# Late gated network of a four-layer gated Flamingo block: combining weights spread by four transfers instead of one, and a group's steps moved

## The chip, the cores and the metric

The kernel runs on the 8 cores of one Trainium2 chip, each with its own eighth of the batch for the late layers. The time is the device time of the slowest core in microseconds (us), the median of several runs.

## The reference, cut to what matters

Eight stages, each a residual on x (64 x 128 x 128): four cross attentions to a context of 77 tokens and four feed-forward networks, each behind a layer norm and scaled by tanh of a gate. The change touches the sixth stage (ffn2, the "gated network") and the ends of the fifth and the seventh (attention 2 and 3) ahead of a feed-forward network.

```python
def _L2_ffn_ref(x, Wg, Wu, Wd, Wr, temperature):
    weights = _routing_weights(x, Wr, temperature)      # B,T,E with E = 8
    gate = jnp.einsum('btd,edi->beti', x, Wg)
    up = jnp.einsum('btd,edi->beti', x, Wu)
    h = jax.nn.silu(gate) * up
    e_out = jnp.einsum('beti,eid->betd', h, Wd)
    return jnp.einsum('bte,betd->btd', weights, e_out)

x = x + jnp.tanh(g_xattn[2]) * _L2_xattn_ref(_layernorm(x), ctx, ctx, fside, mask, ...)
x = x + jnp.tanh(g_ffn[2]) * _L2_ffn_ref(_layernorm(x), ...)
x = x + jnp.tanh(g_xattn[3]) * _L3_xattn_ref(_layernorm(x), ctx, ctx, mask, ...)
x = x + jnp.tanh(g_ffn[3]) * _L3_ffn_ref(_layernorm(x), ...)      # 8 experts, top 2
```

`_routing_weights` takes a sigmoid of the router's logits, the distance to a centre, exponentials of it, a zone, and a fallback to the two best experts, and normalises.

## The kernel before, in words

Up to and with ffn1 every core computes what it needs of all 16 groups; the late stages (class `Late`, L2485) work on the core's own two groups, A and B, of four batch entries (512 tokens) each. Each engine's program is written out by hand, and semaphores order the engines; so the order within an engine is the order of the calls in `Late.pe`, `act`, `pool`, `dve` and `sync`.

An attention of the late part runs A's eight halves (`first_half`) and then B's (`second_half`). Half i of B goes so: TensorE makes the scores of half i + 2 (L783), VectorE adds the mask (L912), takes the maximum (L920) and subtracts it (L922), ScalarE exponentiates (L837), VectorE sums (L927) and inverts (L930), GpSimd weighs (L869, attention 2 alone) and normalises (L878), TensorE turns (L792, L797), ScalarE copies the turned half (L844), and TensorE attends after every second half (L809). Between B's halves stand A's output (L817, L936, L861), A's layer norm for the next network (`stats` L225 and L230, `ln_rstd` L236 and L238, `apply` L244), A's transposes and router product (`pe_prepare` steps 0 and 1, L252 and L1057 in ffn2), A's parts (the high and low parts of xn for products in three pieces, L1269 and L1271) and A's routing.

ffn2 has eight chunks for each group, one an expert. For chunk c TensorE makes gate and up products (`pe_up`, L1068 to L1070), ScalarE the silu (L1146), VectorE the product of silu and up (`dve_hidden`, L1283), GpSimd multiplies it by the token's combining weight for this expert (`pool_weigh`, L1173), and TensorE adds the down product (`pe_down`, L1090), two chunks behind the up product. The weights must stand in every partition, so: VectorE's routing ends with the comb (L1262), TensorE transposes it (`pe_prepare` step 2, L1063), ScalarE copies it to combT (L1140, 8 x 512), SyncE writes that to a DRAM scratch (`sync_out`, L1017), waits, and reads it back with every partition getting all eight rows (`sync_in`, L1027), 16 KB a partition, 2 MB. GpSimd waits for it at chunk 0. A's spread goes to the space of ffn2's raw weights, B's to that of attention's turned halves. Banks of PSUM: gates and ups take six, the down sum one, and one (`MISC`) serves transposes, router products, combs and the attention's output in turn.

Group B's preparation for ffn2 stands between A's chunks: transposes and router product at chunks 4 and 5, the score at 5, distance at 5, zone at 6, fallback at 7, the weights (the last routing step, which gives the comb) and the comb's transposes at B's own chunks 0 and 1. Each function that ScalarE changes to costs a table load of its own line in the profile (sigmoid L1130, exp L1132, silu L1146).

ffn3 (`MoeRelu`) needs, before its first product (L2371), the parts of A (L2456, L2458) and the low pieces of its weights (`pool_low`, L2414, four pieces on GpSimd in halves 4 to 7 of attention 3).

`Late.sync` before:

```python
        f.sync_out(sp, A)
        sp.wait_ge(f.s["high_w"], 4)
        f.sync_in(sp, A)
        f.sync_out(sp, B)
        sp.wait_ge(a.s["pv"], (l.w2.G0 + 2) * T)
        f.sync_in(sp, B)
```

## Time and profile before

| | us |
|---|---|
| median of 3 runs (lowest to highest) | 2037.93 (2034.54 to 2137.22) |
| the profiled execution's own time | 2035.95 |
| its span, slowest core (the others 2017.2 to 2032.0) | 2034.0 |
| TensorE busy | 1874.5 |
| VectorE busy | 1345.6 |
| ScalarE busy | 1109.7 |
| GpSimd busy | 648.2 |
| mean granted clock of the slowest core | 0.963 |

PE is TensorE, DVE VectorE, ACT ScalarE, POOL GpSimd, SPq the DMA issues of SyncE. Times in rows are us from the span's start.

### The profile page before, as it was taken

The page shows a single profiled execution, that of the slowest core. Times are in us where ns is not written, and L with a number is a line of the kernel's source. Part 1 is how long each engine was busy: PE and PEld are TensorE (multiplying, and loading weights), DVE is VectorE, ACT ScalarE, POOL GpSimd, SP SyncE. Part 2 cuts the span into 40 slices and gives each one's busy share as a digit, 9 for nine tenths or more (in the row PEclk, how much of TensorE's full clock was granted, in tenths as well). Part 3 has the DMA queues.
Part 4 walks back from the last instruction along what each step waited for, and adds up shares of the span by engine and source line. Part 5 has one row for each costly group of instructions (what it writes and reads, how often), then busy time and mean ns, then how long its engine had stood idle before and what let it go on. Part 6 is the DMA issues. An engine that isn't in the chain of part 4 may idle for free.

```text
span 2034.0 us, 48817 instructions; the slowest of 8 cores (2017.2 to 2034.0 us)
## 1 busy us (share of the span) xinstructions
PE 1874.5 (92%) x19894; PEld 1464.1 (72%) x19894; DVE 1345.6 (66%) x3611; ACT 1109.7 (55%) x1661; POOL 648.2 (32%) x654
## 2 busy tenths in 40 slices
PE   5999999959999999799999999999998878768899
PEld 3666666748888888577777777777776346556798
DVE  3777777556665663667777766676775688647753
ACT  2555555433434442577777777777775653423421
POOL 3222222105555554323333333333332116434400
PEclk9999999869999999899999999999999898988999
DMA  7000000025445542000000000000000000121000
GB/s 208 9 9 9 9 9 9 3 66 122 90 85 106 105 86 48 7 5 5 5 5 5 8 5 5 5 5 5 2 1 1 21 25 1 43 84 42 2 2 11
DMA packets 32165, 64.59 MB, mean 32 GB/s; under 512 B 5369, under 2 KB 10088, under 8 KB 31176
## 3 DMA queue, kind: packets, MB, share of 16 engines
q1 hardware_dynamic: 30848, 61.11, 12.5%
q8 instruction: 159, 2.61, 0.5%
q10 hardware_dynamic: 1096, 0.37, 0.1%
q14 instruction: 62, 0.51, 0.1%
HBM read 60.39 MB, written 1.08 MB: 30 GB/s over the span
## 4 chain that ended last, share of the span: by engine, by line
PE 64%; DVE 7%; issue 4%; ACT 2%; POOL 1%; DMA 1%; DVEq 0%; SPq 0%; POOLq 0%; ACTq 0%
PE psum L1090 7%; PE psum L1560 6%; PE psum L1512 5%; PE psum L1514 4%; PE psum L1513 4%; PE psum L1068 3%; PE psum L1070 3%; PE psum L1069 3%; PE psum L1526 3%; PE psum L1541 3%; PE psum L1586 3%; PE psum L2382 3%; PE psum L1550 3%; PE psum L2138 3%; PE psum L1593 2%
## 5 line engine op out<-in xcount | busy, mean ns | idle before, releaser
L1817 POOL TENSOR_TENSOR sb_arena<-sb_arena 128x1024 f32<-128x1024 f32 x64 | 122.0, 1906 | 440.7 <-DVE sb_arena L1901 440.7
L1173 POOL TENSOR_TENSOR sb_arena<-sb_arena 128x512 f32<-128x512 f32 x128 | 165.1, 1300 | 175.3 <-DVE sb_arena L1283 121.0
L1889 DVE TENSOR_REDUCE sb_arena<-sb_arena 77x16 f32<-77x1024 f32 (+1 forms) x128 | 154.2, 1205 | 70.0 <-ACT sb_arena L1678 49.7
L1283 DVE TENSOR_TENSOR sb_arena<-sb_arena,psum 128x512 f32<-128x512 f32 x144 | 97.6, 685 | 142.4 <-PE psum L1070 90.6
L1512 PE MATMUL psum<-sb_rounded 128*77 128x512 f32 (+1 forms) x384 | 182.3, 475 | 3.9 <-DVE sb_rounded L1882 3.9
L541 ACT ACTIVATE sb_arena<-psum 77x1024 f32<-77x1024 f32 x128 | 130.8, 1023 | 92.2 <-PE psum L428 92.2
L1146 ACT ACTIVATE sb_arena<-psum 128x512 f32<-128x512 f32 x144 | 86.2, 598 | 167.8 <-PE psum L1070 164.7
L1090 PEld LDWEIGHTS psum<-sb_f_down,sb_arena 128*128 128x128 f32 x1152 | 150.2, 192 | 17.2 <-POOL sb_arena L1173 6.5
L1090 PE MATMUL psum<-sb_f_down,sb_arena 128*128 128x128 f32 x1152 | 153.0, 276 | 3.1 <-POOL sb_arena L1173 3.0
L236 POOL TENSOR_TENSOR sb_ln_ve<-sb_ln_mom,sb_eps 128x4 f32<-128x4 f32 x72 | 20.5, 284 | 424.6 <-DVE sb_ln_mom L230 424.6
L1513 PE MATMUL psum<-sb_rounded 128*77 128x512 f32 (+1 forms) x384 | 151.8, 395 | 0.0
L1514 PE MATMUL psum<-sb_rounded 128*77 128x512 f32 (+1 forms) x384 | 151.8, 395 | 0.0
L1068 PE MATMUL psum<-sb_rounded 128*128 128x512 f32 x320 | 141.7, 443 | 0.0
L1560 PEld LDWEIGHTS psum<-sb_arena 128*128 128x128 f32 x1024 | 121.4, 191 | 14.2 <-issue 10.4
L1070 PE MATMUL psum<-sb_rounded 128*128 128x512 f32 x320 | 127.9, 400 | 0.0
L1560 PE MATMUL psum<-sb_arena 128*128 128x128 f32 x1024 | 126.7, 277 | 1.2 <-ACT sb_arena L1700 1.2
L1069 PE MATMUL psum<-sb_rounded 128*128 128x512 f32 x320 | 127.3, 398 | 0.0
L626 DVE TENSOR_REDUCE sb_arena<-psum 128x8 f32<-128x616 f32 x128 | 101.3, 792 | 32.0 <-PE psum L408 32.0
L408 PE MATMUL psum<-sb_arena 32*128 32x308 f32 x512 | 103.7, 480 | 5.4 <-DVE sb_arena L626 5.4
L244 DVE TENSOR_SCALAR sb_arena<-sb_x,sb_ln_mom,sb_ln_rstd 128x128 f32<-128x128 f32 x228 | 89.2, 452 | 14.9 <-POOL sb_ln_rstd L238 14.9
L1909 DVE TENSOR_TENSOR sb_arena<-psum,sb_arena 77x1024 f32<-77x1024 f32 x64 | 78.1, 1221 | 24.6 <-PE psum L1514 19.6
L1512 PEld LDWEIGHTS psum<-sb_rounded 128*77 128x77 f32 (+1 forms) x384 | 61.5, 160 | 40.8 <-issue 19.4
(315 smaller groups left out, 4570.1 us busy)
## 6 DMA issues: line engine op xcount, KB each, us to landing
sb_arena<-f_spread SPq DMA_DIRECT2D x32, 1024.0 KB
sb_arena<-in_ctx_T_dram SPq DMA_DIRECT2D x16, 154.0 KB, 2.2
sb_arena<-in_ctx_tok_dram SPq DMA_DIRECT2D x16, 154.0 KB
sb_x<-in_x_dram SPq DMA_DIRECT2D x2, 1216.0 KB, 17.0
sb_x_wide<-f_spread SPq DMA_DIRECT2D x1, 2048.0 KB
sb_arena<-f_spread SPq DMA_DIRECT2D x1, 2048.0 KB
sb_x_wide<-in_f_w_dram SPq DMA_DIRECT2D x1, 2048.0 KB, 15.7
sb_x<-in_f_w_dram SPq DMA_DIRECT2D x4, 512.0 KB, 6.9
```

The lines of the kernel that those rows point to most:

```text
L541: act.activation(a.pT[m % 2][:, 2 * hf:2 * hf + 2, :], k.psum[0:S, a.ST[2 * hf]:a.ST[2 * hf] + 2, :], ACT.Exp).then_inc(s["exp"], 1)
L1068: pe.matmul(out, high, f.xh[g.u], start=True, stop=False)
L1069: pe.matmul(out, high, f.xl[g.u], start=False, stop=False)
L1070: return pe.matmul(out, low, f.xh[g.u], start=False, stop=True)
L1090: last = pe.matmul(k.bank(f.Y)[:, t * P:(t + 1) * P], f.h[c % f.ring][:, t * P:(t + 1) * P], w.down[:, c, :], start=(c == 0 and t == 0), s ...
L1173: pool.tensor_tensor(f.h[c % f.ring], f.prod[c % 2], f.spread[g.u][:, c, :], ALU.mult).then_inc(s["h"], 1)
L1512: pe.matmul(bank, high[:, own], w_high[:, cols], start=True, stop=False)
L1513: pe.matmul(bank, high[:, own], w_low[:, cols], start=False, stop=False)
L1514: last = pe.matmul(bank, low[:, own], w_high[:, cols], start=False, stop=True)
L1560: last = pe.matmul(k.bank(f.O)[:, b * P:(b + 1) * P], f.qts[:, p, :], f.ms[:, p, :], start=(p == 0), stop=(p == f.pairs - 1))
L1817: pool.tensor_tensor(q, q, f.inv[1].unsqueeze(2).broadcast_to([P, HEADS, f.hd]), ALU.mult).then_inc(s["qn"], 1)
L1889: dve.tensor_reduce(f.ss[j][0:n], f.sq[j][0:n].rearrange("p (h d) -> p h d", h=HEADS), AX, ALU.add).then_inc(s["ss" + e], 1)
```

## The change

The late gated network reads its combining weights back by four DMAs of two experts each, and GpSimd waits for each at chunks 0, 2, 4 and 6. The first goes on the old semaphore, the others on three semaphores that nothing uses any more at that time. Ahead of B's transfers SyncE waits until A's chunk 6 is weighed (so all of A's transfers have landed). In the second half of both late attentions A's steps for the next network stand one half batch earlier, and A's output is taken ahead of half 4's mask. TensorE's transposes of A's comb stand before up(A,1). Group B's steps stand two chunks earlier (transposes 4 to 2, router and score 5 to 3, distance 5 to 3, zone 6 to 4, fallback 7 to 5, weights B's 0 to A's 6, the comb's transposes B's 1 to A's 7).

```diff
@@ -1379,6 +1379,26 @@
 
     def pair(f, g, c):
         return f.PAIRS[g.n][c]
+
+    def sync_in(f, sp, g):
+
+        through = f.w.spread[g.u].rearrange("(i c) t -> i (c t)", i=len(f.arrivals))
+        n = f.w.routed // len(f.arrivals)
+        for i, (sem, _) in enumerate(f.arrivals):
+            out = f.spread[g.u][:, i * n:(i + 1) * n, :].rearrange("p c t -> p (c t)")
+            sp.dma_start(out, through[i].partition_broadcast(P)).then_inc(sem, 16)
+
+    def pool_weigh(f, pool, g, c):
+        s, m = f.s, f.chunk(g, c)
+        n = f.w.routed // len(f.arrivals)
+        if c == 0:
+            pool.wait_ge(s["spread"], f.spread_in(g))
+        elif c % n == 0:
+            sem, done = f.arrivals[c // n]
+            pool.wait_ge(sem, done + 16 * (g.n + 1))
+        pool.wait_ge(s["prod"], m + 1)
+        wait(pool, s["down"], m - f.ring + 1)
+        pool.tensor_tensor(f.h[c % f.ring], f.prod[c % 2], f.spread[g.u][:, c, :], ALU.mult).then_inc(s["h"], 1)
 
     def since(f, g, c):
 
@@ -2499,6 +2519,8 @@
         l.combT = k.two(TILE, parts=gated.w.E)
         assert moe.E == gated.w.E
         gated.buffers(l, place, attention.pT_all)
+        gated.arrivals = [(gated.s["spread"], 0), (attention.side_in[0], 32), (attention.side_in[1], 16),
+                          (attention.ctx_in[1], 16 * (k.NG // 2))]
         moe.buffers(l, gated.work)
 
     def dead(l, words):
@@ -2519,6 +2541,7 @@
         f.sync_in(sp, A)
         f.sync_out(sp, B)
         sp.wait_ge(a.s["pv"], (l.w2.G0 + 2) * T)
+        sp.wait_ge(f.s["h"], f.W0 + f.w.routed - 1)
         f.sync_in(sp, B)
         sp.wait_ge(f.s["h"], f.W0 + f.w.routed)
         sp.dma_start(e.w2, k.A["f3_w2"]).then_inc(k.s_w["f3_w2"], 16)
@@ -2568,10 +2591,10 @@
                 if i == 1:
                     pe.wait_ge(s["qT"], w.G0 + 2)
                     a.pe_output(pe, w, A)
-                elif i == 5:
+                elif i == 4:
                     pe.wait_ge(s["yt"], w.G0 + 1)
                     prepare(pe, A, 0)
-                elif i == 6:
+                elif i == 5:
                     prepare(pe, A, 1)
 
         k.begin(pe, w2.stage)
@@ -2592,29 +2615,29 @@
         pe.wait_ge(f.s["high_w"], 4)
         f.pe_up(pe, A, 0)
         a.pe_attend(pe, w2, B, T - 1)
+        f.pe_prepare(pe, A, 2)
         pe.wait_ge(s["biased"], n + 8)
         f.pe_up(pe, A, 1)
-        f.pe_prepare(pe, A, 2)
         pe.wait_ge(f.s["combT"], f.G0 + 1)
         a.pe_output(pe, w2, B)
         pe.wait_ge(s["pT"], 2 * (n + 8))
         for c in range(2, 8):
             f.pe_up(pe, A, c)
             f.pe_down(pe, A, c - 2)
-            if c == 4:
+            if c == 2:
                 pe.wait_ge(s["yt"], w2.G0 + 2)
                 f.pe_prepare(pe, B, 0)
-            elif c == 5:
+            elif c == 3:
                 f.pe_prepare(pe, B, 1)
+            elif c == 7:
+                f.pe_prepare(pe, B, 2)
         for c in range(8):
             f.pe_up(pe, B, c)
             if c < 2:
                 f.pe_down(pe, A, c + 6)
             else:
                 f.pe_down(pe, B, c - 2)
-            if c == 1:
-                f.pe_prepare(pe, B, 2)
-            elif c == 3:
+            if c == 3:
                 pe.wait_ge(f.s["combT"], f.G0 + 2)
                 a.pe_keys(pe, w3, A)
             elif c == 4:
@@ -2695,9 +2718,9 @@
                     a.act_exps(act, w, B, i + 2)
                 if i < e.PIECES and w is w3:
                     e.act_high(act, i)
-                if i == 5:
+                if i == 4:
                     copy_x(act, A)
-                elif i == 6:
+                elif i == 5:
                     last(act, A)
 
         k.begin(act, w2.stage)
@@ -2715,17 +2738,16 @@
             f.act_silu(act, A, c)
             if c == 0:
                 a.act_copy_att(act, w2, B)
-            elif c == 1:
                 f.act_copy_comb(act, A)
-            elif c == 4:
+            elif c == 2:
                 f.act_copy_x(act, B)
-            elif c == 5:
+            elif c == 3:
                 f.act_score(act, B)
+            elif c == 7:
+                f.act_copy_comb(act, B)
         for c in range(8):
             f.act_silu(act, B, c)
-            if c == 1:
-                f.act_copy_comb(act, B)
-            elif c == 3:
+            if c == 3:
                 a.act_keys(act, w3, A)
             elif c == 4:
                 a.act_copy_x(act, w3, A)
@@ -2775,15 +2797,15 @@
 
         def second_half(w, stage):
             for i in range(8):
+                if i == 2:
+                    a.pool_add_output(pool, w, A)
                 if i < 7:
                     a.pool_normalise(pool, w, B, i + 1)
+                if i == 2:
+                    k.ln_rstd(pool, A, k.ln_first(stage))
                 if w.fside and i < 6:
                     a.pool_weight_probs(pool, w, B, i + 2)
-                if i == 2:
-                    a.pool_add_output(pool, w, A)
-                elif i == 3:
-                    k.ln_rstd(pool, A, k.ln_first(stage))
-                elif i >= 4 and w is w3:
+                if i >= 4 and w is w3:
                     e.pool_low(pool, i - 4)
 
         pool.wait_ge(l.quant.s["scale_x"], 5)
@@ -2858,6 +2880,8 @@
 
         def second_half(w, stage, parts, route):
             for i in range(8):
+                if i == 2:
+                    a.dve_output(dve, w, A)
                 if i < 6:
                     a.dve_mask_scores(dve, w, B, i + 2)
                 if i < 7:
@@ -2865,27 +2889,29 @@
                 if i < 6:
                     a.dve_softmax(dve, w, B, i + 2)
                 if i == 2:
-                    a.dve_output(dve, w, A)
+                    stats(A, stage, a.s["added"], w.G0 + 1)
                 elif i == 3:
-                    stats(A, stage, a.s["added"], w.G0 + 1)
-                elif i == 4:
                     apply(A, stage)
-                elif i == 6:
+                elif i == 5:
                     parts(dve, A)
                     route(0)
+                elif i == 6:
+                    route(1)
                 elif i == 7:
-                    route(1)
+                    route(2)
 
         def route_gated(step):
             if step == 0:
                 f.dve_route_distance(dve, A)
+            elif step == 1:
+                f.dve_route_zone(dve, A)
             else:
-                f.dve_route_zone(dve, A)
                 f.dve_route_fallback(dve, A)
                 f.dve_route_weights(dve, A)
 
         def route_moe(step):
-            e.dve_route(dve, A, step)
+            if step < 2:
+                e.dve_route(dve, A, step)
 
         k.begin(dve, w2.stage)
         k.ln_stats(dve, A, k.ln_first(w2.stage))
@@ -2907,18 +2933,18 @@
         apply(B, f.w.stage)
         for c in range(2, 8):
             f.dve_hidden(dve, A, c)
-            if c == 5:
+            if c == 3:
                 f.dve_parts(dve, B)
                 f.dve_route_distance(dve, B)
+            elif c == 4:
+                f.dve_route_zone(dve, B)
+            elif c == 5:
+                f.dve_route_fallback(dve, B)
             elif c == 6:
-                f.dve_route_zone(dve, B)
-            elif c == 7:
-                f.dve_route_fallback(dve, B)
+                f.dve_route_weights(dve, B)
         for c in range(8):
             f.dve_hidden(dve, B, c)
-            if c == 0:
-                f.dve_route_weights(dve, B)
-            elif c == 1:
+            if c == 1:
                 f.dve_residual(dve, A)
                 stats(A, w3.stage, f.s["added"], f.G0 + 1)
             elif c == 2:
```

## Rows read from the trace of the kernel before

**Rows 1.** The page, part 1: busy time (share of the span) and instructions.
```profile
PE 1874.5 (92%) x19894; PEld 1464.1 (72%) x19894; DVE 1345.6 (66%) x3611; ACT 1109.7 (55%) x1661; POOL 648.2 (32%) x654
```

**Rows 2.** The chain that ended last, 1560 to 2034 us: start, length, what.
```profile
1772.70 5.25 issue
...
1800.26 16.76 issue
```

**Rows 3.** The timeline, 1720 to 1820 us: start, length, engine, line, tiles, idle before.
```profile
1755.69 0.80 DVE L927 TENSOR_REDUCE sb_arena<-sb_arena 128x8 f32<-128x616 f32 x1 [0.78 <-ACT sb_arena L837]
...
1760.47 0.19 DVE L1236 TENSOR_TENSOR sb_arena<-sb_arena 128x32 f32<-128x32 f32 x1 [0.81 <-ACT sb_arena L1133]
...
1765.24 0.19 DVE L1262 TENSOR_TENSOR sb_arena<-sb_arena 128x32 f32<-128x32 f32 x1
...
1771.68 1.03 POOL L238 TENSOR_TENSOR sb_ln_rstd<-sb_ln_ve,sb_minus_half 128x4 f32<-128x4 f32 x1
1772.81 1.11 DVE L244 TENSOR_SCALAR sb_arena<-sb_x,sb_ln_mom,sb_ln_rstd 128x128 f32<-128x128 f32 x4 [1.49 <-POOL sb_ln_rstd L238]
1778.00 3.71 POOL L1173 TENSOR_TENSOR sb_x<-sb_x,sb_x_wide 128x512 f32<-128x512 f32 x3 [5.29 <-DMA sb_x_wide<-f_spread]
...
1779.40 2.05 PE L1090 MATMUL psum<-sb_f_down,sb_x 128*128 128x128 f32 x8 [10.09 <-POOL sb_x L1173]
...
1803.09 0.19 DVE L1262 TENSOR_TENSOR sb_arena<-sb_arena 128x32 f32<-128x32 f32 x1
...
1817.06 2.49 POOL L1173 TENSOR_TENSOR sb_x<-sb_x,sb_arena 128x512 f32<-128x512 f32 x2 [16.80 <-DMA sb_arena<-f_spread]
...
1818.47 2.04 PE L1090 MATMUL psum<-sb_f_down,sb_x 128*128 128x128 f32 x8 [11.80 <-POOL sb_x L1173]
```

**Rows 4.** The timeline of SyncE, 1740 to 1850 us.
```profile
1766.73 0.29 SPq L1017 DMA_DIRECT2D f_spread<-sb_arena  x1
1768.29 0.33 SPq L1027 DMA_DIRECT2D sb_x_wide<-f_spread  x1
1805.00 0.28 SPq L1017 DMA_DIRECT2D f_spread<-sb_arena  x1
1806.55 0.32 SPq L1027 DMA_DIRECT2D sb_arena<-f_spread  x1
```

**Rows 5.** DMA issues of the span: count, KB each, median us to landing.
```profile
sb_x<-in_f_w_dram SPq DMA_DIRECT2D x4, 512.0 KB, 6.9
...
sb_x_wide<-in_f_gate_dram SPq DMA_DIRECT2D x1, 512.0 KB, 4.0
```

**Rows 6.** Windows: length, busy of PE, PEld, DVE, ACT, POOL, granted clock, DMA share, GB/s.
```profile
1770.00:1772.00 2.00, 0.00 (x0) 0.00 (x0) 1.25 (x9) 0.00 (x0) 0.52 (x2) 1.00 0.98 287
1772.00:1774.00 2.00, 0.00 (x0) 0.00 (x0) 1.11 (x4) 0.00 (x0) 0.70 (x1) 0.53 1.03 328
...
1818.00:1822.00 4.00, 3.53 (x12) 3.19 (x13) 1.79 (x2) 0.17 (x1) 3.92 (x5) 0.50 0.82 332
1822.00:1826.00 4.00, 4.00 (x21) 3.40 (x20) 1.58 (x5) 1.54 (x3) 1.32 (x2) 0.84 0.00 0
...
1780.00:1800.00 20.00, 18.57 (x109) 15.98 (x108) 10.13 (x33) 9.16 (x14) 7.95 (x7) 0.94 0.00 1
...
1844.00:1846.00 2.00, 0.55 (x3) 0.55 (x4) 1.97 (x5) 0.00 (x0) 1.42 (x2) 0.50 1.01 414
```

**Rows 7.** The timeline of ScalarE's silus, 1782 to 1788 us.
```profile
1782.65 0.60 ACT L1146 ACTIVATE sb_x<-psum 128x512 f32<-128x512 f32 x1 [13.40 <-PE psum L1070]
...
1787.65 0.60 ACT L1146 ACTIVATE sb_x<-psum 128x512 f32<-128x512 f32 x1
```

**Rows 8.** The timeline, 1903 to 1919 us, attention 3's end.
```profile
1903.12 3.19 DVE L244 TENSOR_SCALAR sb_arena<-sb_x,sb_ln_mom,sb_ln_rstd 128x128 f32<-128x128 f32 x4
...
1913.49 5.16 POOL L2414 TENSOR_TENSOR sb_rounded<-sb_x,sb_rounded 128x1024 fp32r<-128x1024 f32 x2
...
1918.76 0.65 PE L2371 MATMUL psum<-sb_rounded 128*128 128x512 f32 x1 [4.03 <-issue]
```

## The prediction

> **What bounds the kernel now.** The page of the profile comes first: TensorE is busy 92% of the span [rows 1], so over most of the kernel only its own work counts, and a change pays where TensorE stands still. The chain of waits is read next, over the last 470 us. It holds two long pieces in which no engine of it works, 5.25 us before 1778.00 and 16.76 us before 1817.06 [rows 2]; both end with GpSimd's first weighing (L1173) of a group of the late gated network. The timeline names the cause: GpSimd waited for the DMA out of f_spread, and TensorE, which needs the weighed chunk for its down product, stood 10.09 us and 11.80 us [rows 3]. SyncE's timeline splits the wait: 16 KB out at 1766.73, the 2 MB spread issued at 1768.29 (so the way out took 1.6), first weighing at 1778.00, 9.7 us after the issue; for group B 1805.00, 1806.55, 1817.06, so 10.5 us [rows 3, 4]. The stages before (up to 1660 us) are untouched, and the last one, the mixture of experts, is TensorE's own work once it has started.
>
> **Part 1, the second half of a batch of attention 2 (ffn2's steps one half batch earlier).** VectorE sets this stretch: it has two idle pieces only, 0.78 us before the sum of half 7 and 0.81 us in the routing, where it waits for ScalarE's exponentials [rows 3]. The new order moves the same instructions before each other; none goes. I walk it: the parts and the distance now stand between the softmax and the sum of half 7, and cover the first wait; that sum stands between distance and zone, and covers the second. So the comb is ready 0.8 to 1.6 us earlier than 1765.43, not the 4 us of a half batch. Against it ScalarE's score, with its table loads, now stands ahead of the copies of the turned halves 6 and 7, so the last attend and the copy of the attention come about 1.5 us later, just beside the comb's transposes, which no longer wait for up(A,1). Bounds 2 us earlier (both waits gone) and 2 us later (ScalarE's order rules); I take 0.6 us earlier: the out DMA at 1766.1.
>
> **Part 2, four transfers for group A.** One transfer of 512 KB is not in the trace in this form. Nearest rows: the load of the gate weights, also 512 KB, landed 4.0 us after its issue; the four loads of 512 KB behind each other have a median of 6.9 [rows 5]. From the inside: the big spread kept the DMA engines busy from about 1770 (a share of 0.98 and 287 GB/s in 1770 to 1772 [rows 6]), so 1.7 us after the issue, and took 9.7 in all; with 1.0 at the end, 7.0 is movement, of which a quarter is 1.75: 1.7 + 1.75 + 1.0 = 4.4 us. Bounds 4.0 and 9.7 (all four land together); I take 4.4, near the gate load. Smaller rows don't throttle it: in 1844 to 1846, when the four loads with 4 KB a partition ran, 414 GB/s went through [rows 6]. So: out 1766.1, issue 1767.7, first quarter 1772.1. What is late next is GpSimd itself: it must do B's add and rstd first, which ended at 1771.68 + 1.03 = 1772.7 [rows 3] and end 0.6 earlier, 1772.1: no further gain below that. First weighing T0 = 1772.1 instead of 1778.00: **5.9 us less**. Later quarters come 1.75 us apart, and chunk 2 is weighed 2.5 us after chunk 0, chunks 4 and 6 long after: the three new waits on GpSimd are met, cost nothing, and would cost the difference if a quarter came over 2.5 us behind the first. SyncE issues four DMAs instead of one, some 0.5 us each, with nothing else queued there.
> VectorE's apply of B (1.11 us alone) now falls beside the weighings; the same four instructions took 3.19 us beside GpSimd's work in attention 3 [rows 8]. TensorE's transposes of B stand behind it. Bounds 0 and 2.1; I take **1 us more**.
>
> **Part 3, group B's steps two chunks earlier.** In the run before, the silu of A's chunk 3 starts at 1782.65, of chunk 5 at 1787.65 [rows 7], and behind it stands the score with its table loads. The score moves from behind chunk 5 to behind chunk 3: 5.0 us earlier, less about 1 us as B's transposes and router products now stand ahead of it in the same chunks. From there to the comb the same three hidden products and the same routing stand in VectorE's line as before. So the comb, ready at 1803.09 + 0.19 = 1803.3 (25.3 us behind the first weighing) [rows 3], comes 21.4 us behind T0. Then transposes, copy and out as before: 3.2 us until the spread is issued (1803.3 to 1806.55), and 4.4 instead of 10.5 us to the first quarter: 21.4 + 3.2 + 4.4 = 29.0 against 39.06: **10.0 us less**. The new wait on SyncE, for the weighing of A's chunk 6, is met at about T0 + 21.4, ahead of the issue at 24.6; behind it stand only B's transfers and the load of ffn3's second weights, needed 100 us later. If the comb came earlier still, that wait would hold B at T0 + 21.4. TensorE by then has up(B,0) to up(B,2) and A's last two down products to do, until about T0 + 28.6, so of its stall of 11.80 us some 2 stay. Bounds 5 (comb not earlier, quarter at 5.5) and 12 us less (stall gone).
>
> **Part 4, the clock.** The granted clock fell from 1.00 to 0.53 while TensorE was idle (1770 to 1774) and was 0.50 in 1818 to 1822 behind B's stall, 0.84 in 1822 to 1826 [rows 6]: some 5 us at 1.2 instead of 2.4 GHz, of which half is lost, 2.7. With a stall of 2 us the clock may hold. Bounds 0 and 2.7; I take **1 us less**. A's stall keeps about 5 us, and its slow restart.
>
> **Part 5, the second half of attention 3 (the same reordering ahead of ffn3).** The experts start with TensorE's first product at 1918.76, behind GpSimd's last two low pieces (1913.49, 5.16 us), which stand behind the normalising of half 7 [rows 8], and that behind VectorE's sum of half 7. Ahead of this sum VectorE now does parts and the first routing step, in the trace 2.4 and some 2.5 us without GpSimd's interference; 0.8 of it fell idle before, and 2.1 comes back as the apply no longer meets a low piece (3.19 to 1.11). 2.4 + 2.5 - 0.8 - 2.1 = **2 us more**. Bounds: 0 (GpSimd idle anyway) and 6.5, if the parts stand behind a low piece, 2.5 to 3 us, and the routing too.
>
> **Sum.** -5.9 + 1.0 - 10.0 - 1.0 + 2.0 = -13.9 us. The profiled execution took 2035.95 us (span 2034.0 and 1.95 around it); 2035.95 - 13.9 = **2022 us**. The median of the runs shown is 2037.93, 2 us above the profiled one. All eight cores show the same two waits, so the slowest gains like the rest.
>
> **A rule against it.** The issue-to-weighing time of 9.7 us for 2 MB [rows 3, 4] can be laid beside the Trainium skill, DMA: Bandwidth & Descriptors, sections Anatomy of one DMA and Rules for kernel authors: join small transfers into large ones, as each pays about 2.0 us besides its bytes at 436 GB/s. By that formula (stated for GpSimd-issued copies) an estimate is 6.8 us for the whole, 3.2 for a quarter, and 12.8 for four one behind the other. The sum by it would have T0 still held by GpSimd at 1772.1, and B at -11.2 instead of -10.0, so 2021 us; the penalty on the last quarter, 3 us over this trace's whole, is met by the 16 us that pass until chunk 6.
>
> **The rivals.**
> (a) *The quarters land together.* The four rings of packets are served alike and nothing is weighed before some 10 us. Then A gains 0.6, B 4, minus 2 in attention 3, and 1 for the apply is not paid: 2035.95 - 2.6 = 2033 us. Against it: four landings together behind issues 0.6 apart would have a median above 8 us, and the trace has 6.9 [rows 5].
> (b) *The experts start late.* Part 5 at its upper bound, 6.5: 2026.5 us. For it: VectorE's small instructions did stand behind GpSimd's pieces there.
> (c) *Slower: the clock stays low.* The place is the sixteen chunks. In 1780 to 1800 TensorE is busy 18.57 of 20 us at a clock of 0.94 [rows 6]; at 1.2 GHz that work fills up to twice the time. Should shorter gaps spread over the chunks (a wait at each quarter, the comb's wait at chunk 7) leave the clock at 0.5 through both groups, some 43 us, up to 37 us are added and 14 gained: near 2059 us; from some 15 us of these chunks at the low clock, which now pass at the high one, it is slower than before. Against it: in A's chunks before, gaps of 2 us stood and the clock was 0.94.
> (d) *More than forecast.* B's stall goes wholly, the clock holds, attention 3 costs nothing: -5.9 + 1 - 12 - 2.7 = -19.6: 2016 us.
>
> **How the numbers follow.** The forecast's own case, terms near the values taken: 0.62. (d) 0.10, (b) 0.10, (a) 0.10, (c) 0.04, what I have not seen 0.04. The range takes the forecast, (b) and (d) with their bounds: **2014 to 2030 us**, 0.82 less something for the unseen. 2% is 41 us, about what a measurement of this kernel can tell from no change: no case but the end of (c) reaches it. Faster by over 2%: 0.01; within 2%: 0.98; slower by over 2%: 0.01.
>
> **What would show it.** After the change: GpSimd's first weighing of A 5 to 6 us after the first of four issues or less, TensorE's wait before A's first down product near 5 us, before B's 0 to 4; three waits of GpSimd on quarters near zero; out DMA of A within 2 us of 1766, of B near 1795; TensorE's first product of the experts near 1905 (1918.76 less 13.9). Wrong would be: the first weighing 9 us behind its issue, a stall at chunk 2, 4 or 6, B's out DMA as far from A's as now (38.3 us), or a granted clock near 0.5 through the chunks.

## The result and the profile after

The changed kernel takes 2030.74 us (median of 20 runs, 2024.67 to 2249.02), the kernel before 2040.58 (20 runs) beside it on one chip; the ratio is 0.9954, with a 95% interval of 0.9932 to 0.9976: 9 us less, 5 to 14. Forecast were 13.9 us less, 2022 (2014 to 2030); 2030.74 stands just outside. The direction was right, the size too large. Executions in a slower state (up to 2257 us) are in both medians, not in the ratio.

The page of the changed kernel, parts 1, 4 and 6:

```profile
PE 1897.3 (93%) x19894; PEld 1479.0 (73%) x19894; DVE 1341.8 (66%) x3611; ACT 1110.7 (55%) x1661; POOL 647.7 (32%) x654
...
PE 66%; DVE 6%; issue 3%; ACT 2%; POOL 1%; DMA 1%; DVEq 0%; SPq 0%; POOLq 0%; ACTq 0%
...
sb_x_wide<-f_spread SPq DMA_DIRECT2D x4, 512.0 KB, 8.3
sb_arena<-f_spread SPq DMA_DIRECT2D x4, 512.0 KB, 8.6
```

The same instructions as before [rows 1]. The span of this execution, 2037.7 us, is 3.7 longer than the span before; yet from GpSimd's first low piece of ffn2's gate weights (L1421) to the store of A the slowest core has 252.0 us instead of 261.2. That piece starts at 1733.9 us instead of 1721.0: 12.9 us were lost ahead of it, where no instruction is changed; why stays open. So stretches are compared below, not spans.

The chain of waits, core 3:

```profile
1788.72 1.14 issue
1789.89 1.27 POOL sb_x L1401
1791.30 2.05 PE psum L1090 x8
...
1813.93 7.34 issue
1821.32 1.27 POOL sb_x L1401
1822.72 1.67 PE psum L1090 x8
```

The pieces of 5.25 and 16.76 us [rows 2] are now 1.14 and 7.34 us; the weighing is L1401 here. SyncE's timeline:

```profile
1782.30 0.29 SPq L1017 DMA_DIRECT2D f_spread<-sb_arena  x1
1783.86 2.57 SPq L1389 DMA_DIRECT2D sb_x_wide<-f_spread  x4
1813.27 0.28 SPq L1017 DMA_DIRECT2D f_spread<-sb_arena  x1
1814.82 2.76 SPq L1389 DMA_DIRECT2D sb_arena<-f_spread  x4
```

From the first of four issues to the weighing A now has 6.0 us and B 6.5, instead of 9.7 and 10.5 [rows 3, 4], and B's way out comes 31.0 us behind A's instead of 38.3. The timeline of core 3 around it:

```profile
1749.71 0.69 DVE L936 TENSOR_TENSOR sb_arena<-psum,sb_a_bo 128x512 f32<-128x512 f32 x1 [1.11 <-PE psum L817]
...
1772.45 0.18 DVE L1223 TENSOR_SCALAR sb_arena<-sb_arena 128x32 f32<-128x32 f32 x1 [1.32 <-ACT sb_arena L1130]
1774.61 2.29 PE L792 MATMUL psum<-sb_ident 128*128 128x128 f32 x12 [1.39 <-ACT sb_arena L844]
1779.78 0.19 DVE L1262 TENSOR_TENSOR sb_arena<-sb_arena 128x32 f32<-128x32 f32 x1
1781.05 0.60 PE L1063 MATMUL psum<-sb_ident,sb_arena 128*8 128x128 f32 x4
...
1787.69 1.03 POOL L238 TENSOR_TENSOR sb_ln_rstd<-sb_ln_ve,sb_minus_half 128x4 f32<-128x4 f32 x1
1789.89 3.72 POOL L1401 TENSOR_TENSOR sb_x<-sb_x,sb_x_wide 128x512 f32<-128x512 f32 x3 [1.18 <-DMA sb_x_wide<-f_spread]
1791.30 2.05 PE L1090 MATMUL psum<-sb_f_down,sb_x 128*128 128x128 f32 x8 [5.99 <-POOL sb_x L1401]
...
1812.02 0.60 PE L1063 MATMUL psum<-sb_ident,sb_arena 128*8 128x128 f32 x4 [2.59 <-DVE sb_arena L1262]
...
1821.32 2.49 POOL L1401 TENSOR_TENSOR sb_x<-sb_x,sb_arena 128x512 f32<-128x512 f32 x2 [7.38 <-DMA sb_arena<-f_spread]
1822.72 1.67 PE L1090 MATMUL psum<-sb_f_down,sb_x 128*128 128x128 f32 x8 [2.57 <-POOL sb_x L1401]
```

VectorE's waits of 0.78 and 0.81 us [rows 3] are gone, and two others, 1.11 and 1.32, stand in its line ahead of the comb. TensorE's transposes of A's comb start 1.27 us behind it (0.25 in best1 below), and GpSimd's first weighing stands 1.2 us behind the end of its rstd of B. Before B's weighing TensorE's stall of 11.80 us [rows 3] is 2.57, but 2.59 us stand ahead of the comb of B. The clock is in the windows (columns as in rows 6):

```profile
1788.00:1790.00 2.00, 0.00 (x0) 0.00 (x0) 1.11 (x4) 0.00 (x0) 0.82 (x2) 0.75 0.82 309
1790.00:1792.00 2.00, 0.70 (x3) 0.73 (x4) 0.69 (x1) 0.00 (x0) 2.00 (x2) 0.50 0.99 395
...
1812.00:1814.00 2.00, 1.98 (x9) 1.62 (x10) 0.57 (x1) 0.97 (x2) 1.28 (x1) 0.72 0.00 0
1822.00:1826.00 4.00, 3.28 (x13) 2.92 (x14) 1.53 (x2) 0.29 (x1) 3.92 (x5) 0.64 1.12 340
```

Each of the three stalls, 5.99, 2.59 and 2.57 us, is followed by a granted clock of 0.5 to 0.72.

**All eight cores.** The prediction was worked out on core 3. The table gives medians over the eight cores of one profiled execution, in us; each number is the difference of two start times in a core's timeline. The marks: L (first low piece, L1421), outA and outB (the 16 KB out, L1017), wA and wB (first weighing of A and of B), raw (SyncE's load of the experts' raw weights), moe (the experts' first product), st (store of A).

| kernel | L to outA | outA to wA | wA to outB | outB to wB | wB to raw | raw to moe | moe to st | L to st | slowest core |
|---|---|---|---|---|---|---|---|---|---|
| before | 47.1 | 9.1 | 27.4 | 10.3 | 22.0 | 78.3 | 63.5 | 257.9 | 261.2 |
| changed | 48.4 | 6.4 | 24.2 | 6.3 | 20.3 | 80.3 | 63.1 | 248.5 | 252.0 |
| t4_only | 47.3 | 6.4 | 27.0 | 6.4 | 22.3 | 78.4 | 63.5 | 251.4 | 257.4 |
| moves_only | 48.8 | 8.7 | 23.8 | 8.9 | 22.6 | 80.4 | 63.1 | 255.4 | 261.8 |
| b_unmoved | 48.4 | 6.4 | 27.6 | 6.0 | 21.9 | 79.5 | 63.1 | 253.7 | 258.4 |
| no_half_shift | 47.6 | 8.4 | 23.2 | 6.4 | 20.3 | 78.3 | 63.5 | 247.6 | 254.0 |
| prep_late | 50.2 | 5.9 | 23.2 | 6.1 | 20.3 | 79.5 | 63.1 | 248.7 | 252.1 |
| act_late | 49.1 | 6.4 | 23.8 | 6.3 | 20.3 | 79.9 | 63.0 | 248.6 | 252.2 |
| w3_old | 48.4 | 6.7 | 23.4 | 6.8 | 21.1 | 78.3 | 63.5 | 249.3 | 251.1 |
| load_later | 48.4 | 6.4 | 24.1 | 5.7 | 20.3 | 80.3 | 63.0 | 248.4 | 252.0 |
| pieces2 | 48.8 | 6.4 | 24.4 | 6.5 | 20.3 | 79.5 | 63.1 | 251.2 | 255.0 |
| best1 | 47.2 | 6.3 | 23.1 | 6.4 | 20.3 | 78.3 | 63.5 | 246.0 | 247.8 |

### The profile page after: what moved, and what is told of

It reads as the page before. It is cut to its first block, busy times and chain, and to the rows that moved or that the text cites. A ratio compares the mean times of both kernels' runs of the same rounds, so it can differ in the third digit from the quotient of the medians.

```text
span 2037.7 us, 48823 instructions; the slowest of 8 cores (2014.6 to 2037.7 us)
## 1 busy us (share of the span) xinstructions
PE 1897.3 (93%) x19894; PEld 1479.0 (73%) x19894; DVE 1341.8 (66%) x3611; ACT 1110.7 (55%) x1661; POOL 647.7 (32%) x654
## 4 chain that ended last, share of the span: by engine, by line
PE 66%; DVE 6%; issue 3%; ACT 2%; POOL 1%; DMA 1%; DVEq 0%; SPq 0%; POOLq 0%; ACTq 0%
PE psum L1090 7%; PE psum L1580 6%; PE psum L1532 5%; PE psum L1534 4%; PE psum L1533 4%; PE psum L1068 3%; PE psum L2158 3%; PE psum L1070 3%; PE psum L1069 3%; PE psum L1546 3%; PE psum L1561 3%; PE psum L1606 3%; PE psum L2402 3%; PE psum L1570 3%; PE psum L1613 2%
## 5 line engine op out<-in xcount | busy, mean ns | idle before, releaser
L236 POOL TENSOR_TENSOR sb_ln_ve<-sb_ln_mom,sb_eps 128x4 f32<-128x4 f32 x72 | 20.4, 283 | 433.6 <-DVE sb_ln_mom L230 433.6
```

## The experiments

My theory after the result: every mechanism is there, but the sizes were read off the slowest core, and the half-batch move costs instead of giving. The rival: the four transfers alone did it.

**t4_only, moves_only.** The change taken apart: the four transfers without a step moved, and the moves with the one transfer.

```diff
 (in short)
 t4_only:    + gated.arrivals = [four]; sync_in and pool_weigh by quarters; SyncE's wait for A's chunk 6; all orders as before
 moves_only: - gated.arrivals = [four]; sync_in and pool_weigh as before; all orders as changed
```

> The kernel before with the four transfers (and SyncE's wait for A's chunk 6) alone; every step stands at its old place. Stretches are medians over the eight cores of one profile, as in the two kernels already read: from A's out DMA to A's first weighing 9.1 us before and 6.4 after; from B's out DMA to B's first weighing 10.3 and 6.3. Theory (the transfers' gain was mis-sized on the slowest core; on most cores it is 2.7 + 4.0 us, and the moves give the other 3): 6.4 and 6.3 here, B's comb 25.6 us behind A's first weighing as before, and 6 to 7 us less in the whole. Rival (splitting pays only because the steps were moved, since GpSimd is not ready for A's first quarter): first weighing of A 8 to 9 us behind the out DMA, under 5 us less in the whole.

> The kernel after with each group's weights in one transfer again; all steps stay moved. Theory: A's first weighing 9 us behind its out DMA, B's 10 us; B's comb 22.3 us behind A's first weighing as after; the comb of A no earlier than before, so 2 to 3 us less than before in the whole, all of it from group B's steps. Rival (the moves are what pays, the split is hidden): within 2 us of the kernel after.

The times of the whole are too wide for it: 0.9997 (0.9968 to 1.0025) and 0.9993 (0.9979 to 1.0007). The stretches are not: 251.4 and 255.4 us, against 257.9 and 248.5. The transfers alone give 6.5, the moves alone 2.5, both 9.4: the transfers are the larger part, but not all, and they need no moved step, since A is weighed 6.4 us behind its way out in t4_only too. The quarter saves 2.7 us on A (9.1 to 6.4) and 3.9 on B (10.3 to 6.4), not 5.3 and 6.1.

**b_unmoved, no_half_shift.** The changed kernel with one of its two moves undone: group B's steps back at their chunks; or the second halves of attention 2 and 3 back in their order (the transposes of A's comb stay ahead of up(A,1)).

```diff
 b_unmoved (the same on ScalarE and VectorE):
-            if c == 2: ... f.pe_prepare(pe, B, 0)
+            if c == 4: ... f.pe_prepare(pe, B, 0)
 no_half_shift (the same on ScalarE, GpSimd and VectorE):
-                elif i == 4: ... prepare(pe, A, 0)
+                elif i == 5: ... prepare(pe, A, 0)
```

> The kernel after with group B's steps at their old chunks (the comb's transposes of B at B's chunk 1 again); the half-batch move and four transfers stay. Theory (the two-chunk move brings the comb of B 3.4 us earlier, and this is all in the open): from A's first weighing to B's comb 25.6 us instead of 22.3, the whole 3 to 4 us above the kernel after. Rival (with the short transfer TensorE has work until B's first quarter lands, so an earlier comb is hidden): under 1 us.

> The kernel after with the second halves of both late attentions in their old order (group B's steps stay two chunks earlier, four transfers). Theory (the half-batch move costs time: 1.2 us ahead of A's out DMA, about 2 us from the end of group B to the first product of ffn3): the stretch from GpSimd's first low piece of ffn2 to A's out DMA is 47.1 instead of 48.4 us, the stretch from the raw load of ffn3's weights to ffn3's first product 78.3 instead of 80.3, and the whole about 3 us below the kernel after. Rival (the later comb is chance, or is caused by TensorE's clock in this profile): within 1 us of the kernel after, both stretches as after.

Measured 0.9982 (0.9971 to 0.9994) and 0.9968 (0.9956 to 0.9981), 253.7 and 247.6 us. So the two-chunk move of B is worth 5.2 us beside the short transfers (expected were 3 to 4), nearly all in wA to outB (27.6 to 24.2) and behind wB (21.9 to 20.3). Without the half-batch move the stretch is 0.9 us shorter at the median core, not 3 as expected, though raw to moe came back to 78.3 and the weighing of A stands 2 us farther behind its way out (8.4). The slowest core has 254.0 us against 252.0, and the two ratios overlap, so this run alone doesn't show that the move costs time; best1 does.

**best1.** As no_half_shift, and the transposes of A's comb and ScalarE's copy back too: four transfers and B's steps, nothing else.

```diff
         a.pe_attend(pe, w2, B, T - 1)
-        f.pe_prepare(pe, A, 2)
         pe.wait_ge(s["biased"], n + 8)
         f.pe_up(pe, A, 1)
+        f.pe_prepare(pe, A, 2)
```

> The four transfers and group B's steps two chunks earlier, but attention's second half, the third transposes of A (behind the up product of chunk 1) and ScalarE's copy of A's weights (behind silu 1) back where they stood before. Theory: the half-batch move gives nothing that the end depends on and costs twice, 1.0 us between A's combining weights and their way out and 2.0 us between SyncE's load of the experts' raw weights and the first expert product. So, medians over the cores: weights of A to their way out 1.5 us (2.5 in the changed kernel), way out to the first weighing 6.4, raw load to first expert product 78.3 (80.3), and the first low piece to the store of A 246.0 us against 248.5 in the changed kernel and 257.9 in the kernel before: about 0.994 of the kernel before, 2 to 2.5 us faster than the changed kernel. Rival, the earlier combining weights of A are needed by what follows (GpSimd's and VectorE's queues behind them): the first weighing of A comes at 56 us after the first low piece instead of 53.7, and the stretch is 248 us or more.

2024.83 us (6 runs), 0.9935 (0.9919 to 0.995); the stretch 246.0 us, as expected to the tenth, the slowest core 247.8. The way out of A is 1.5 us behind its comb again. Core 0, timelines of the changed kernel and of best1:

```profile
1756.06 0.18 DVE L1223 TENSOR_SCALAR sb_arena<-sb_arena 128x32 f32<-128x32 f32 x1 [1.32 <-ACT sb_arena L1130]
1756.39 0.79 DVE L927 TENSOR_REDUCE sb_arena<-sb_arena 128x8 f32<-128x616 f32 x1
...
1757.56 1.22 POOL L878 TENSOR_TENSOR sb_arena<-sb_arena 128x616 f32<-128x616 f32 x1 [1.57 <-DVE sb_arena L930]
1758.22 2.57 PE L792 MATMUL psum<-sb_ident 128*128 128x128 f32 x12 [3.04 <-ACT sb_arena L844]
...
1763.39 0.19 DVE L1262 TENSOR_TENSOR sb_arena<-sb_arena 128x32 f32<-128x32 f32 x1
1764.68 0.60 PE L1063 MATMUL psum<-sb_ident,sb_arena 128*8 128x128 f32 x4
```

```profile
1749.32 0.80 DVE L927 TENSOR_REDUCE sb_arena<-sb_arena 128x8 f32<-128x616 f32 x1 [0.78 <-ACT sb_arena L837]
...
1754.10 0.19 DVE L1236 TENSOR_TENSOR sb_arena<-sb_arena 128x32 f32<-128x32 f32 x1 [0.81 <-ACT sb_arena L1133]
...
1758.86 0.19 DVE L1262 TENSOR_TENSOR sb_arena<-sb_arena 128x32 f32<-128x32 f32 x1
1759.11 0.60 PE L1063 MATMUL psum<-sb_ident,sb_arena 128*8 128x128 f32 x4 [1.43 <-DVE sb_arena L1262]
```

In best1 TensorE has attention 2 behind it and waits for the comb (1.43 us). In the changed kernel the comb waits for TensorE, 1.1 us. VectorE's sum of half 7 now stands behind the parts and the start of the distance, 7.0 us ahead of the comb instead of 9.5; GpSimd's normalising of half 7 waits for it, and TensorE's turning of that half, the copy and the last attend follow. TensorE's wait of 3.04 us for a copy that stands behind ScalarE's score is 1.39 on core 3, where the transposes come just as late (1.27 us).

**prep_late.** Of best1's edits only the last one, on the changed kernel (ScalarE's copy goes with it).

> The changed kernel with only the third transposes of A back behind the up product of chunk 1 and ScalarE's copy of A's combining weights back behind silu 1. Theory, the 1.0 us that A's weights take longer on their way out (2.5 us against 1.5) is these two edits' doing and is passed on to the first weighing: way out after 1.5 us, first low piece to first weighing of A 53.7 us instead of 54.8, the stretch to the store of A 247.4 us instead of 248.5. Rival, the first weighing is set by GpSimd's own queue (group B's rstd), and that by when TensorE ends attention 2's last product, which these edits don't touch: the way out comes 1.0 us earlier, but the weighing stays at 54.8 us and the stretch at 248.5.

The rival is right on the whole (248.7 us), and both are wrong on the way out: not 1.0 us earlier but 1.8 later (50.2), since up(A,1) then stands ahead of the transposes and the comb is long ready. The weighing follows only 5.9 us behind that, 1.4 later than changed; wA to outB is 1.0 shorter. So beside the half-batch move the early transposes make 0.2 us of difference (248.5 and 248.7). Beside the old order they cost 1.6 us (no_half_shift 247.6, best1 246.0). There, on core 0, TensorE waits for the comb with up(A,1) still ahead of it:

```profile
1766.81 1.01 PE L1063 MATMUL psum<-sb_ident,sb_arena 128*8 128x128 f32 x4 [3.01 <-DVE sb_arena L1262]
```

The output of B and its layer norm stand behind that, and GpSimd's rstd of B ends 56.0 us behind L (median) instead of best1's 53.4.

**act_late.** ScalarE's score of A behind its copy of half 6.

```diff
+                if i == 6 and w is w2:
+                    last(act, A)
...
-                elif i == 5:
+                elif i == 5 and w is w3:
```

> The changed kernel with ScalarE's score of A in attention 2 (two table loads of 1.28 us and three activations, 3.2 us in all) behind its copy of the turned half batch 6 instead of ahead of it. TensorE's wait of 3.04 us for that copy must go. Theory A, the wait is worth nothing, since what then goes out first is the combining weights of A, whose chain on VectorE begins 1.1 us later by the copy put ahead of the score: combining weights 46.9 us after the first low piece (45.9), way out 1.5 to 1.9 us later (2.5), first weighing of A at 54.5 to 55.0 us (54.8), stretch to the store of A 248.0 to 249.0 us (248.5). Theory B, TensorE's late end of attention 2 is what holds the output of B, the rstd and with it the first weighing: that comes 1 us or more earlier (under 53.8 us), and the stretch is 247.5 us or less.

Near theory A's numbers: 248.6 us, the way out 1.6 us behind the comb instead of 2.5, the comb at 47.5 us behind L instead of 45.9 (more than the 1.1 expected, so the weighing is at 55.5). But the test is weaker than its theory. The wait for the copy went, and another of the same length stands in its place, on core 0:

```profile
1760.14 1.21 POOL L878 TENSOR_TENSOR sb_arena<-sb_arena 128x616 f32<-128x616 f32 x1 [2.53 <-DVE sb_arena L930]
1761.41 1.10 PE L797 MATMUL psum<-sb_ident,sb_arena 128*77 128x128 f32 x8 [3.06 <-POOL sb_arena L878]
...
1766.22 0.60 PE L1063 MATMUL psum<-sb_ident,sb_arena 128*8 128x128 f32 x4 [1.31 <-DVE sb_arena L1262]
```

TensorE now waits for GpSimd's normalising of half 7 (2.5 to 3.1 us on all eight cores), which waits for VectorE's sum. So ScalarE's order is not what its stall hangs on; what the stretch would be without a stall, this run doesn't show.

**w3_old.** Attention 3's second half back as before, attention 2's kept as changed (edits as in no_half_shift, for the one attention).

> The changed kernel with attention 3's second half put back as before (its half-batch move undone on all four engines), attention 2's kept moved. Theory, the 2.0 us that the changed kernel takes longer between SyncE's load of the experts' raw weights and the first expert product come from this half alone, and a part returns behind it: raw load to first low piece 62.1 us (63.4), low piece to first expert product 16.2 (16.9), product to the store of A 63.5 (63.1), so 246.9 us from the first low piece of the second feed-forward to the store of A instead of 248.5; everything ahead of the raw load as in the changed kernel (way out of A 2.5 us, first weighing 6.4 us later). Rival, the 2.0 us come from where group B's steps leave TensorE and VectorE at the raw load, not from attention 3's own order: 80.3 us from raw load to first expert product stay.

Raw to moe 78.3 us, moe to st 63.5: the 2.0 us and the 0.4 that come back are this half's doing. This is part 5's mechanism as forecast: in the changed kernel, on core 0, the sum of half 7 comes 73.3 us behind raw instead of 70.3, the last low pieces stand behind it, and 1.0 us is won back from there to the first product. The stretch as a whole, 249.3, missed the 246.9 expected: four of this execution's cores had a late quarter of B (7.7 to 8.1 us); the other four have 247.6 to 247.9.

**load_later.** The experts' 2 MB load issued behind all of B's weighings.

```diff
-        sp.wait_ge(f.s["h"], f.W0 + f.w.routed)
+        sp.wait_ge(f.s["h"], f.W0 + 2 * f.w.routed)
         sp.dma_start(e.w2, k.A["f3_w2"])
```

> The changed kernel with the experts' 2 MB weight load on SyncE's queue issued only once all of group B's chunks are weighed, instead of right behind group B's four spread transfers. Theory A, the first quarter of B is slowed and spread out over the cores (3.9 to 6.5 us from issue to landing) by that load beside it: way out of B to its first weighing near 5.3 us on all cores instead of 5.3 to 8.1 (median 6.3), and the stretch from the first low piece to the store of A about 1 us shorter. Theory B, it is the eight cores' own spread transfers (and the store and read-back through memory) that spread the landings: no change, median 6.0 to 6.6 us and the same spread, 247.5 to 249 us in all.

The median of outB to wB is 5.7 us (6.3 and 5.8 in two executions of the changed kernel), two cores still have 7.0 and 7.6, and the stretch is 248.4. A quarter can be late without that load.

**pieces2.** Two transfers of 1 MB.

```diff
-        gated.arrivals = [(gated.s["spread"], 0), (attention.side_in[0], 32), ...]
+        gated.arrivals = [(gated.s["spread"], 0), (attention.side_in[0], 32)]
```

> The changed kernel with two transfers of 1 MB instead of four of 512 KB. Theory A, a piece lands later in proportion to its bytes (2 MB 7.1 to 9.7 us, 512 KB 4.4 to 5.0 us from issue to weighing on A): the first half of A about 0.9 us later than a quarter, hidden up to 6.4 us behind GpSimd's rstd of B, so way out to first weighing of A 6.4 to 7, and for B 7.2 us against 6.3; the stretch to the store of A 249.5 us against 248.5. Theory B, most of the landing time is fixed and only the last transfer of a set counts its bytes: within 0.3 us of the changed kernel everywhere. A third, the fourth or third transfer was late and GpSimd waited in the middle: none is seen in the changed kernel, so nothing can be gained here.

outA to wA is 6.4 us as with quarters, outB to wB 6.5 (7.2 expected), the stretch 251.2 (249.5 expected). On the quickest core outB to wB is 6.2 us, with quarters 5.3, with the whole 8.2: 0.9 us more for 0.5 MB, 2.0 more for the next 1 MB. So, as an estimate from these three numbers, on a quick core a piece of m MB is weighed some 4.4 + 1.9 m us behind the way out, of which 1.5 lie ahead of the issue. In this one execution three cores had a late arrival of both groups (7.6 to 8.0 us), so 251.2 settles no price of halves.

**best1_again, after_again.** Both once more, side by side.

> The version without the half-batch move again, beside the changed kernel on one chip. Theory: first low piece to store of A 246.0 us against 248.5, and the time 2 us or more below the changed kernel's (0.9935 of the kernel before against 0.9954). Rival, the difference of 2.5 us in the cores' medians is not that of the slowest core, which is one of those whose first quarter of B lands late: then the two times differ by less than 1 us.

> The changed kernel again, beside the version without the half-batch move on one chip: 0.9954 of the kernel before (0.9932 to 0.9976), 248.5 us from the first low piece to the store of A at the median core, and one or two cores with 251 to 252 us, which set the time. Rival, the 252 us of the slowest core were a chance of that one execution: no core is above 250 us.

0.9937 (0.9914 to 0.996) and 0.9971 (0.9948 to 0.9993) of the kernel before; stretches 245.6 and 248.4 us, slowest cores 250.7 and 251.8. best1's gain over the changed kernel on the median core is 2.5 us in the first pair and 2.8 in this one; the ratios differ by 0.0034, 7 us, and by 0.0019 before, with intervals that overlap: on the whole time the gain is likely, its size not settled. Five of best1's seven times here are 2023.52 to 2027.02, all below the lowest of the changed kernel's twelve, 2027.34. The rival has something: on the slowest core the two differ by 1.1 us in this pair, by 4.2 in the first. Two cores of the changed kernel stand at 251.8 again, so the slowest one's 252 was no chance.

## Why the prediction missed

2030.74 is 8.7 us above 2022. Of these, 4.6 are the base: the forecast subtracted from the one profiled execution, 2035.95, and the median beside which the change was measured is 2040.58. The other 4.1 are the change's size, and the largest loss in it stands at the first weighing of A.

By the forecast's own parts, against the median core (core 3 in brackets):

- **Part 1 failed.** Forecast: A's comb and way out 0.6 us earlier. Measured 1.3 later (2.7): the comb 0.2 later, the way out 2.5 us behind it instead of 1.5. The walk saw the two waits of VectorE go, rightly, but not that the output of A, moved ahead, would wait for TensorE (1.11), and the distance for ScalarE's score (1.32), which was asked for as soon as its logits were there. VectorE's line holds the same work ahead of the comb in any order, so its waits were what could be won, and 2.4 us of new ones took the place of 1.6. On core 3 the comb came 1.6 us later; the waits explain 0.8 of that. That core was one of three whose comb stood 44.2 us behind L before, the others had 45.7 to 46.0; now all have 45.8 to 46.2.
- **Part 2 failed at its cap and was mis-sized.** T0 was to come 5.9 us earlier; counted from L it came 1.2 (1.0) earlier. The cap that the prediction named, GpSimd's rstd of B, was to end 0.6 us earlier with A's comb. It ends 54.8 us behind L on seven cores (55.2 on the eighth) instead of 53.3 (51.7): 1.5 (3.1) later, since the output of B stands behind TensorE's late end of attention 2 (best1, where that end is early, has 53.4 again). Before, GpSimd had waited between that rstd and its first weighing 2.2 to 3.8 us on seven cores and 5.29 on core 3 [rows 3]. On six cores this wait is now gone, and no shorter transfer could win more there: 2.7 us won, 1.5 given back, at the median. Of core 3's 4.9 us that lack, 3.7 are the rstd, and 1.2 its wait for a quarter that came 6.0 us behind its issue instead of 4.4. The movement had been taken as 7.0 us for 2 MB from the slowest core's 9.7. From way out to weighing the median core had 9.1 (A) and 10.3 us (B), the quickest 8.6 and 8.2, core 3 11.3 and 12.1. "All eight cores show the same two waits" is true of the waits and false of their lengths.
- **The apply of B** was put at 1.0 more: on core 3 it took 1.11 us as before, at 1788.83, since GpSimd began late.
- **Part 3 was right in the move, mis-sized in the quarter.** Forecast -10.0; wA to wB is 7.2 less (7.6). B's comb comes 22.3 us behind T0 (21.9), forecast 21.4. The quarter gives 4.0 of the 6.1 forecast. SyncE's new wait is met at 1811.5, the issue comes at 1814.82.
- **Part 4**, -1.0: wB to raw, where the clock behind B's stall would show, 1.7 less (0.7). It is 22.3 in t4_only and 21.9 in b_unmoved, so it came with B's earlier steps; how much of it is the clock's is not shown.
- **Part 5**, +2.0, was right in mechanism and size (w3_old): raw to moe 2.0 more, then 0.4 back in the experts.

Sum at the median core 1.3 - 2.7 - 3.2 - 4.0 - 1.7 + 2.0 - 0.4 = -8.7; the medians of the whole stretch differ by 9.4, core 3's by 9.2, and the ratio says 9.4 of 2040.58. On core 3 4.7 us lack of the 13.9: 4.9 at T0, 1.4 from there to B's weighing (-7.6 where -10.0 and the apply's 1.0 stood), 0.3 from wB to raw, and 1.9 the other way in attention 3 and the experts, where this core lost 0.1 instead of 2.0. None of the rivals came. For (a), on core 3 the medians from issue to landing, 8.3 and 8.6 us, are above the 8 that it named (the other cores have 5.8 to 8.6); but the first quarters were weighed 6.0 and 6.5 us behind their issue and not 10, and on no core did GpSimd wait for a later one. (b) would have cost 6.5 us ahead of the experts, not 2.0. For (c), the clock over 1780 to 1800 of core 3 is 0.83, low in and behind the stall. For (d), attention 3 did cost, and B's stall on core 3 did not go wholly.

Beside the trace's lengths stood the estimate by the Trainium skill, DMA: Bandwidth & Descriptors, section Anatomy of one DMA: 3.2 us for a quarter and 6.8 for the whole, by a formula stated for GpSimd-issued copies. Here SyncE issues, and the quarter of B takes 3.9 to 6.5 us from issue to weighing, the whole 6.6 to 10.5: the estimate of the whole is met on the quickest core, the quarter stands 0.7 us above its estimate there. The page's difference, 3.6 us, is nearer to the 4.0 measured at B than my 6.1 from one core.

## What to carry to other kernels

Size a transfer's saving over all cores, not on the slowest one: it is slow because its transfer was, and that part of the wait doesn't shrink by the share of bytes. A shorter transfer wins at most its consumer's wait for it: ask on each core what the consumer does until then, and whether the change makes that later. A step moved earlier in a queue that is busy up to its last result wins little but that queue's waits; list each wait that the new neighbours bring before counting on it. When several moves are made together, try each alone: here the half-batch move, with the transposes moved for it, cost more than it gave, and without the two the stretch is 2.5 us shorter still.

## What the runs showed that was not expected

A first quarter of B that comes late behind the way out can cost twice. In the changed kernel cores with 5.3 to 7.3 us need 20.3 us from wB to raw, and cores 3 and 7, with 8.0 and 7.7, need 21.8 and 21.9; whole stretches are 248.4 to 250.8 against 252.0 and 251.8. Behind its weighing core 3 had a clock of 0.64 (1822 to 1826, above); core 0, whose first quarter came at 5.6 us and whose TensorE did not stall for it, kept 1.00 (window, core 0):

```profile
1802.00:1806.00 4.00, 4.00 (x24) 3.18 (x23) 2.62 (x12) 1.13 (x2) 3.76 (x5) 1.00 1.05 391
```

In the ten profiled executions with B's steps moved and its weights in quarters or halves, every core up to 7.04 us has 20.2 to 20.4 us there, every core above 7.6 us 21.7 or more, and between them both occur. That the clock makes the difference is argued from these windows and not shown by a run of its own. Which cores are late changes from run to run; what makes them late stays open (cores were late without the experts' load behind the quarters too). Some core is late in each of these executions, and the slowest core's 3 us or so lie mostly there; in after_again one of the two cores at 251.8 had 7.5 us and only 20.2 behind it, but its way out of A came 2.4 us later than most.
